# Attention stage of a graph layer: key and value products cut into halves with a pair between, gathered pairs dealt out anew over the steps, loads and statistics regrouped

## The chip, the cores and the metric

The kernel runs on one core of a Trainium2 chip. The metric is the device time of one execution in microseconds (us), the median over runs; lower is better. TensorE (PE) does the matrix products, VectorE (DVE) and ScalarE (ACT) the elementwise work, GpSimd (POOL) starts the indirect transfers and SyncE (SP) the plain ones.

## What is computed

`x` holds 2500 nodes with 512 channels. Three parts are summed and followed by a mixture of experts:

```python
xn = layernorm(x)
# graph part: 20000 edges each way, 8 relations, own weights for heads and tails
H_all = einsum('rod,nd->rno', W_rel, xn) + b_rel[:, None, :]
agg = segment_sum(H_all[rel, tails], heads, N) + segment_sum(H_all[rel + R, heads], tails, N)
gnn = relu(xn @ W_self.T + b_self + agg)
# linear attention, 8 heads
z = layernorm(xn) * ln_gamma + ln_beta
q, k, v = elu(z @ Wq.T + bq) + 1, elu(z @ Wk.T + bk) + 1, z @ Wv.T + bv
kv, ksum = einsum('hnd,hne->hde', k, v), k.sum(tokens)
mix = (q @ kv / (q . ksum + 1e-8)) @ Wo.T + bo + xn
x = x + gnn + mix
# then: top-2 routing over 8 experts, with modulation, on layernorm(x), added to x
```

(The reference passes 42500 edges to the graph part as `src`, `dst` and a type.)

## The kernel before

The nodes are 20 tiles of 128 rows. Every float32 product is made from two rounded parts of each operand, a high and a low word: for each of four 128-row pieces `k` of a weight three matmuls of 128x512, so 12 matmuls a tile. A weight piece is loaded to `Wraw`, ACT copies its high word to `Wh` (`hi_w`), DVE subtracts it for the low word `Wl` (`lo_w`).

Each engine runs its own written-out program; the order below is fixed by the code, and semaphores alone tie the engines together.

1. **Start.** SP loads `x` in groups, DVE takes mean and variance of a group (`group_stats`), POOL the root (`power`), DVE the bias `nb`, ACT normalises (`norm`, in place), PE transposes each tile (`x_tr`), ACT and DVE cut it into `xTh` and `xTl` (`x_lo`).
2. **Products.** For each of 17 weights `q` (16 relations and the self weight) and each tile `i`: 12 matmuls into one of four PSUM banks, a DVE eviction with the bias (`evict`) into one of four rows of `HS`, and a store by SP to memory (`h_heads`, `h_tails`). PE may be at most four tiles ahead of the evictions. The words of weight `q+1` are made during weight `q`, at tiles named in `hi_w` and `lo_w` calls. During `q` = 1 to 3 DVE also counts and sorts the edges (`sort_ops`, four operations a tile). From `q` = 9 on, pairs run along too.
3. **Pairs.** The sorted edges are 372 pairs of 128-row blocks. For each pair POOL starts two gathers of 128 rows (`G`, or free tiles of `xb`), ACT copies the high word (`hi_pair`), DVE builds the selector `ohr` and the low word `Gr` (`st_pre`), PE sums with four matmuls, and DVE adds the bank into `acc` (`st_add`). The first `SA` = 176 pairs go with the products, on four gather buffers; the other 196 go with the attention, on seven: the gather of pair n+7 waits until PE is done with pair n.
4. **Attention.** 44 steps of eight places `s` = 0..7. Stages overlap: A loads and transposes a tile (steps 1 to 40), B makes key and value of it (steps 2 to 21), C adds it to `kv` (steps 3 to 22), Q, U, O, V, Y make query, output and projection (steps 22 to 45, the last ones behind the loop). I call steps 0 to 21 the key/value steps and those from 22 on the query steps. `pair_of_step(it, s)` says which pair PE takes at which place; ACT and DVE prepare it two places ahead (`pair_after`). The 196 pairs are spread evenly over steps 0 to 40, four or five each.
5. **Experts.** Router, gathers of the chosen rows, products, sums. It starts only when all pairs are added and the last attention tile is out.

Two lines set how pairs lie over the steps:

```python
a, b = ((NP - SA) * t // PSTEPS for t in (it, it + 1))
places = sorted((1, 3, 5, 7, 0, 4)[:b - a])
```

Of the kernel before, what the change touches and what calls it, by code (L numbers as in the profile page):

```python
# [13 lines left out]
P = 128  # L14
N = 2500
# [16 lines left out]
PSTEPS = 41  # L32
NX = 8
NI = 16
NSL = (2 * NPAD - NX) // P + NX
EPS = 1e-5
# [33 lines left out]

def cuts(st):

    return st % 2 if st < SA else (st - SA) % 4
# [23 lines left out]

def pair_of_step(it, s):

    if not 0 <= it < PSTEPS:  # L100
        return None
    a, b = ((NP - SA) * t // PSTEPS for t in (it, it + 1))
    places = sorted((1, 3, 5, 7, 0, 4)[:b - a])
    return SA + a + places.index(s) if s in places else None


def pair_after(it, s):

    return pair_of_step(it + (s + 2) // 8, (s + 2) % 8)


FIRST = [pair_of_step(0, s) for s in range(2) if pair_of_step(0, s) is not None]
# [9 lines left out]
def build(nc, x, src, dst, et, w_all, b_all, gam_col, bet_col, insT, gate, rmod, gamw, betw, out,  # L122
          hh_d, ht_d, xn_d, tab_d):
    with ExitStack() as ctx:
# [175 lines left out]
        def zmix(i):  # L300
            places = [xb[:, j, :] for j in (12, 13, 14, 15, 21)] + [UM[:, j, :] for j in (0, 1, 2, 3, 8, 9, 10, 11)] + \
                [Wraw[:, 0, :], Wraw[:, 1, :]] + [xb[:, j, :] for j in (24, 25, 26, 27, 20)]
# [32 lines left out]

        def load_w(sp, q, k):
            wait(sp, "w_lo", KC * q + k - 1)
            sp.dma_start(Wraw[:, k % 2, :], wsrc[KC * ORDER[q] + k]).then_inc(S(f"w_raw{k % 2}"), 16)

        def hi_w(act, q, k):  # L340
            act.wait_ge(S(f"w_raw{k % 2}"), 16 * (2 * q + k // 2 + 1))
            act.activation(hi_of(q, k), Wraw[:, k % 2, :], ACT.Copy).then_inc(S("w_hi"), 1)  # L342

        def lo_w(dve, q, k):
            dve.wait_ge(S("w_hi"), KC * q + k + 1)
            dve.tensor_tensor(lo_of(q, k), Wraw[:, k % 2, :], hi_of(q, k).bitcast(F32), ALU.subtract).then_inc(S("w_lo"), 1)  # L346
# [7 lines left out]
        def _(sp):  # L354
            def load_group(g):
                a, b = 5 * g, min(5 * g + 5, NT - 1)
# [6 lines left out]
            load_group(1)  # L363
            load_b(sp, ORDER[0], 0)
            for j, v in enumerate((src, dst, et)):
                sp.dma_start(eI[:, j, 0:ECOL], v[0:ECOL * P].rearrange("(p c) -> p c", p=P)).then_inc(S("e_in"), 16)
            for k in range(2, KC):
                load_w(sp, 0, k)
            for g in (2, 3):
                load_group(g)  # L370
            sp.wait_ge(S("x_pad"), 1)
            sp.dma_start(acc[0:N - (NT - 1) * P, (NT - 1) * D:NT * D], x[(NT - 1) * P:N, :]).then_inc(S("x_in3"), 16)
# [6 lines left out]
            for q in range(NQ):  # L379
                for i in range(NT):  # L380
# [8 lines left out]
                    if i == 9:  # L389
# [27 lines left out]
            def step(it, A=None, L=None, B=None, C=None, Q=None, U=None, O=None, V=None, Y=None):  # L417
# [3 lines left out]
                if it == 0:  # L421
                    for k in range(2):
                        load_w(sp, QV, k)
                    sp.wait_ge(S("h_ev"), NT * NQ)
                    load_b(sp, WV, 0)
                    for k in range(2, KC):
# [1154 lines left out]
```

## Time and profile before

| | |
|---|---|
| median of 3 runs | 2204.32 us (2201.44 to 2204.99) |
| profiled execution | 2207.67 us, its span 2205.8 us |
| PE busy | 2009.3 us, 91% of the span |
| DVE busy | 1776.4 us, 81% |
| POOL busy | 1357.0 us, 62% |
| ACT busy | 733.7 us, 33% |
| mean granted clock of PE | 0.960 of full speed |

The span is counted from the first to the last instruction; the execution's own time lies 1.9 us above it, and 3.35 us above the median of the runs. A stage is read from the rows of its own stretch: which engine sits idle there, and what ends the wait.

### The profile page before, as it was taken

To read this page: it belongs to the slowest core of one execution; us is meant where nothing else is said; L and a number is where in the kernel's file an instruction comes from. 1 tells how busy PE (TensorE), PEld (TensorE's weight loads), DVE (VectorE), ACT (ScalarE), POOL (GpSimd) and SP (SyncE) were. 2 spreads that over 40 slices of the span, in tenths; PEclk is the share of its full clock that TensorE was granted. 3 is DMA by queue.
4 is the path that set the end of the run, shared out by engine and by line. 5 is a ranking of instruction groups with operands and counts; after the bars stand their busy time and mean duration, and the time that the engine had idled before them with its cause. 6 is when DMAs were issued, how large, how long until landed. Compare 5 with 4: busy or idle time off the path is not lost.

```text
span 2205.8 us, 29291 instructions
## 1 busy us (share of the span) xinstructions
PE 2009.3 (91%) x9264; PEld 1556.4 (71%) x9264; DVE 1776.4 (81%) x3579; ACT 733.7 (33%) x1027; POOL 1357.0 (62%) x1205
## 2 busy tenths in 40 slices
PE   5999899999999999999999968988879998648997
PEld 4878777777778888788888746666657777536882
DVE  5698988898888888788888878777889999785447
ACT  3200000000003333333333356566667776451110
POOL 1006777777717777777777778777787776005650
PEclk9999999999999999999999989999999999868995
DMA  5523222222117777787778787776666667344548
GB/s 209 183 106 120 97 100 92 87 73 92 54 43 239 248 241 231 239 245 240 234 250 243 225 233 241 230 215 211 185 207 213 207 214 176 113 155 134 163 146 291
DMA packets 175632, 398.51 MB, mean 181 GB/s; under 512 B 35752, under 2 KB 36136, under 8 KB 175480
## 3 DMA queue, kind: packets, MB, share of 16 engines
q0 software_dynamic: 77776, 220.47, 35.1%
q1 hardware_dynamic: 97704, 176.16, 22.5%
q8 instruction: 77, 1.26, 0.2%
q14 instruction: 75, 0.61, 0.1%
HBM read 283.99 MB, written 112.53 MB: 180 GB/s over the span
## 4 chain that ended last, share of the span: by engine, by line
PE 68%; DVE 17%; DMA 4%; POOL 4%; issue 4%; ACT 2%; DVEq 1%; SPq 0%; ACTq 0%; POOLq 0%
PE ps L774 16%; PE ps L776 16%; PE ps L775 16%; PE ps L804 6%; PE ps L805 5%; PE ps L796 4%; POOL G L567 2%; DVE Gr L1178 2%; POOL xb L567 2%; DVE HS L1169 2%; PE ps L862 1%; DVE G L1101 1%; DVE xTl L1178 1%; DMA G<-h_heads,tbl 1%; PE ps L989 1%
## 5 line engine op out<-in xcount | busy, mean ns | idle before, releaser
L774 PE MATMUL ps<-Wh,xTh 128*128 128x512 f32 x1600 | 643.9, 402 | 16.9 <-DVE Wl L346 10.4
L775 PE MATMUL ps<-Wl,xTh 128*128 128x512 f32 x1600 | 630.0, 394 | 0.0
L776 PE MATMUL ps<-Wh,xTl 128*128 128x512 f32 x1600 | 629.8, 394 | 0.0
L567 POOL DMA_INDIRECT G<-h_heads,tbl x366 | 457.7, 1251 | 212.9 <-issue 119.1
L542 POOL DMA_INDIRECT table_scratch<-msg x333 | 331.4, 995 | 220.9 <-DVE msg L1108 119.6
L612 ACT ACTIVATE spp<-G 128x1024 fp32r<-128x1024 f32 x232 | 245.4, 1059 | 430.8 <-PE ps L805 223.4
L774 PEld LDWEIGHTS ps<-Wh,xTh 128*128 128x128 f32 x1600 | 303.7, 190 | 86.6 <-DVE Wl L346 11.2
L776 PEld LDWEIGHTS ps<-Wh,xTl 128*128 128x128 f32 x1600 | 303.2, 189 | 65.7
L775 PEld LDWEIGHTS ps<-Wl,xTh 128*128 128x128 f32 x1600 | 303.6, 190 | 62.8
L1169 DVE TENSOR_TENSOR HS<-ps,brd 128x512 f32<-128x512 f32 x320 | 220.6, 689 | 157.2 <-PE ps L776 146.8
L1184 DVE TENSOR_TENSOR acc<-ps,acc 128x512 f32 x372 | 255.0, 686 | 69.9 <-PE ps L805 60.6
L567 POOL DMA_INDIRECT G<-h_tails,tbl x210 | 256.1, 1219 | 68.6 <-issue 57.6
L1178 DVE TENSOR_TENSOR Gr<-G,spp 128x1024 fp32r<-128x1024 f32 x232 | 283.1, 1220 | 13.7 <-ACT spp L612 13.3
L804 PE MATMUL ps<-spp,ohr 128*128 128x512 f32 x548 | 226.0, 412 | 38.6 <-DVE Gr L1178 26.3
L342 ACT ACTIVATE Wh<-Wraw 128x512 fp32r<-128x512 f32 x80 | 49.8, 624 | 564.1 <-DMA Wraw<-in_w_all 444.7
L567 POOL DMA_INDIRECT xb<-h_tails,tbl x162 | 194.1, 1198 | 52.3 <-issue 45.0
L805 PE MATMUL ps<-Gr,ohr 128*128 128x512 f32 x464 | 183.7, 396 | 0.0
L804 PEld LDWEIGHTS ps<-spp,ohr 128*128 128x128 f32 x548 | 103.8, 190 | 76.9 <-DVE Gr L1178 37.0
L796 PE MATMUL ps<-G 128*128 128x372 f16 x666 | 121.1, 322 | 0.1
L1175 DVE TENSOR_TENSOR ohr<-iotaf,tbl 128x256 fp32r<-128x256 f32 x274 | 116.2, 424 | 0.0
L1122 DVE TENSOR_SCALAR G<-G 128x128 f16<-128x128 f16 x333 | 112.6, 338 | 0.0
L804 PE MATMUL ps<-xTh,xTl 128*128 128x512 f32 x196 | 83.8, 428 | 28.3 <-DVE Gr L1178 18.7
(291 smaller groups left out, 2927.4 us busy)
## 6 DMA issues: line engine op xcount, KB each, us to landing
h_heads<-HS SPq DMA_DIRECT2D x160, 256.0 KB, 2.0
h_tails<-HS SPq DMA_DIRECT2D x160, 256.0 KB, 3.7
Wraw<-in_w_all SPq DMA_DIRECT2D x84, 256.0 KB, 4.0
xb<-xn_scratch SPq DMA_DIRECT2D x60, 256.0 KB, 4.3
G<-h_heads SPq DMA_DIRECT2D x40, 256.0 KB, 4.5
xb<-in_betw SPq DMA_DIRECT2D x32, 256.0 KB, 4.5
G<-h_heads,tbl POOLq DMA_INDIRECT x366, 4.6
table_scratch<-msg POOLq DMA_INDIRECT x333
```

Source lines behind the costliest of these rows:

```text
L542: pool.indirect_dma_start(out=tab_d, out_offset=bass.IndirectOffsetOnAxis(ap=adr[:, c:c + 1], axis=0), in_=pay[:, c, :], in_offset=None).t ...
L567: pool.indirect_dma_start(out=raw(st)[:, j, :], out_offset=None, in_=hh_d if st < SH else ht_d, in_offset=bass.IndirectOffsetOnAxis(ap=tbl ...
L612: act.activation(high(st), raw(st), ACT.Copy).then_inc(S("st_hi"), 1)
L774: a = pe.matmul(ps, lh(k), rh(k), start=first and k == 0, stop=False)
L775: a = pe.matmul(ps, lh(k), rl(k), start=False, stop=False)
L776: a = pe.matmul(ps, ll(k), rh(k), start=False, stop=k == KC - 1)
L796: a = pe.matmul(psb[5 + j][:, 0:TH], so_p[:, c % SO, j, :], so_t[:, c % SO, :], start=c == 0, stop=c == EC - 1)
L804: pe.matmul(ps, hot(st)[:, j, :], high(st)[:, j, :], start=j == 0, stop=False)
L805: a = pe.matmul(ps, hot(st)[:, j, :], low(st)[:, j, :], start=False, stop=j == 1)
L1169: dve.tensor_tensor(to, psb[i % HB][:], brd[:, q % 2, :], ALU.add).then_inc(S("h_ev"), 1)
L1178: dve.tensor_tensor(low(st), raw(st), high(st).bitcast(F32), ALU.subtract).then_inc(S("st_lo"), 1)
L1184: dve.tensor_tensor(acc[:, bass.ds(col, D)], pair_bank(st)[:], acc[:, bass.ds(col, D)], ALU.add).then_inc(S("st_ad"), 1)
```

## The change

- **Start.** `x` is loaded and its statistics are taken in groups of 2, 3, 5, 5 and 5 tiles instead of 5, 5, 5 and 5; ACT's `norm` is now by single tiles between the cuts, and PE waits for a tile, not for a group. All four pieces of the first weight are loaded at once (pieces 2 and 3 into free rows of `HS`).
- **Words spread.** In the products the words of the next weight are made at tiles 1, 5, 9 and 13 (for the first weight 6, 9, 12 and 15) on ACT, one tile later on DVE, instead of 2, 7, 12, 17 and one later.
- **Attention start.** The words of the value weight are made at places 4 and 6 of steps 0 and 1, not all four ahead of step 0. Only the key bias is loaded at once; the other biases come at step 8, and are cut at steps 16 and 17.
- **Halves.** On PE the key product is cut into two halves at places 1 and 2, the value product at places 3 and 4; a pair may stand at place 2. The sum into `kv` moves from place 0 to 3, and the eight-row side matmuls (`bw`) go one to place 0 and one to place 3, at steps 6 to 21 instead of 3 to 18.
- **Pairs.** They are prepared three places ahead (`LEAD`), and run over 43 steps with new shares: 11 in steps 0 to 3, 101 in steps 4 to 21, 6 in steps 22 and 23, and 78 in steps 24 to 42.
- **Weights of query and output** are loaded at steps 10 to 13, and 19, 20, 23, 24, instead of 4 to 7 and 19 to 22.

```diff
-PSTEPS = 41
+PSTEPS = 43
+LEAD = 3
+XG = ((0, 2), (2, 5), (5, 10), (10, 15), (15, 20))
...
+def words_at(q):
+    return (6, 9, 12, 15) if q == 0 else (1, 5, 9, 13)
...
+def pairs_before(it):
+    share = [4, 4, 6, 8] + [11] * 18 + [6, 6] + [8] * (PSTEPS - 24)
+    return SA + (NP - SA) * sum(share[:it]) // sum(share)
...
-    a, b = ((NP - SA) * t // PSTEPS for t in (it, it + 1))
-    places = sorted((1, 3, 5, 7, 0, 4)[:b - a])
-    return SA + a + places.index(s) if s in places else None
+    a, b = pairs_before(it), pairs_before(it + 1)
+    places = sorted((1, 3, 5, 7, 0, 2)[:b - a])
+    return a + places.index(s) if s in places else None
...
-    return pair_of_step(it + (s + 2) // 8, (s + 2) % 8)
+    return pair_of_step(it + (s + LEAD) // 8, (s + LEAD) % 8)
...
+        def raw_w(q, k):
+            return HS[:, k, :] if q == 0 and k >= 2 else Wraw[:, k % 2, :]
...
-                        sp.wait_ge(S("xn_ok"), g + 1)
+                        sp.wait_ge(S("xn_ok"), 5 * g + 5)
...
-                    if i % 5 == 2:
+                    if i in words_at(q):
                         wait(act, "h_pe", NT * q)
-                        hi_w(act, q + 1, i // 5)
+                        hi_w(act, q + 1, words_at(q).index(i))
...
-                if it == 0:
-                    for k in range(KC):
-                        hi_w(act, QV, k)
...
+                    if s in (4, 6) and it < 2:
+                        hi_w(act, QV, 2 * it + s // 2 - 2)
...
+                        pe.matmul(psb[2][:], onr, HSr[:, 0, :], start=True, stop=False)
+                        half(psb[2][:], QK, (0, 1), False)
+                    if s == 2 and B is not None:
+                        half(psb[2][:], QK, (2, 3), False).then_inc(S("m_k"), 1)
...
-                        proj(psb[3][:], 0, QV, "m_p1")
+                        half(psb[3][:], QV, (0, 1), True)
+                    if s == 4 and B is not None:
+                        half(psb[3][:], QV, (2, 3), True).then_inc(S("m_p1"), 1)
...
-                if i % 5 == 3:
-                    lo_w(dve, q + 1, i // 5)
+                if i - 1 in words_at(q):
+                    lo_w(dve, q + 1, words_at(q).index(i - 1))
...
-                        if st >= SA + 2:
-                            st_add(st - 2)
+                        if st >= SA + LEAD:
+                            st_add(st - LEAD)
```

What the change moves in the engines' programs, at the three places that the prediction speaks of. First ACT at the start, before: `Wh` are the high words of the first weight, `acc` the normalised tiles, `xTh` the cut of a transposed tile.

```order
2 L342 ACTIVATE Wh<-Wraw 128x512 x2
3 L600 ACTIVATE acc<-acc,nb,rs 128x512 x5
4 L342 ACTIVATE Wh<-Wraw 128x512 x2
5 L623 ACTIVATE xTh<-ps 128x4x128
6 L600 ACTIVATE acc<-acc,nb,rs 128x512 x5
7 L623 ACTIVATE xTh<-ps 128x4x128 x2
```

And ACT at the start of the changed kernel:

```order
2 L362 ACTIVATE Wh<-Wraw 128x512 x2
3 L624 ACTIVATE acc<-acc,nb,rs 128x512 x2
4 L362 ACTIVATE Wh<-HS 128x512 x2
5 L647 ACTIVATE xTh<-ps 128x4x128 x2
6 L624 ACTIVATE acc<-acc,nb,rs 128x512 x3
7 L647 ACTIVATE xTh<-ps 128x4x128
8 L624 ACTIVATE acc<-acc,nb,rs 128x512
9 L647 ACTIVATE xTh<-ps 128x4x128
```

Two tiles instead of five are normalised ahead of the first cut, and the second cut now stands ahead of the next normalisations.

Second, ACT where the products end and the attention begins, before (`Wh` are now the high words of the value weight, the 128x1024 rows those of pairs, `xb<-xb,nb` the first normalised tile of the attention):

```order
82 L342 ACTIVATE Wh<-Wraw 128x512
83 L612 ACTIVATE spp<-G 128x1024 x4
84 L342 ACTIVATE Wh<-Wraw 128x512 x4
85 L612 ACTIVATE spp<-G 128x1024
86 L635 ACTIVATE xb<-xb,nb,rs 128x512
87 L612 ACTIVATE xTh<-G 128x1024 x2
88 L612 ACTIVATE spp<-xb 128x1024 x2
89 L612 ACTIVATE xTh<-xb 128x1024
90 L635 ACTIVATE xb<-xb,nb,rs 128x512
```

and in the changed kernel:

```order
105 L635 ACTIVATE spp<-G 128x1024 x9
106 L659 ACTIVATE xb<-xb,nb,rs 128x512
107 L362 ACTIVATE Wh<-Wraw 128x512
108 L635 ACTIVATE xTh<-G 128x1024
109 L362 ACTIVATE Wh<-Wraw 128x512
110 L635 ACTIVATE xTh<-G 128x1024
111 L659 ACTIVATE xb<-xb,nb,rs 128x512
112 L362 ACTIVATE Wh<-Wraw 128x512
113 L666 ACTIVATE xb<-ps,bcol,gcol 128x128 x4
```

The four high words no longer stand together ahead of the second pair.

Last, ACT at the end of the loop of attention steps, before (L612 is the high word of a pair; L696 cuts a query tile in steps 40 to 43, L658 an output tile):

```order
527 L612 ACTIVATE xTh<-xb 128x1024
528 L687 ACTIVATE xb<-ps 128x512
529 L688 ACTIVATE xb<-ps 128x512
530 L612 ACTIVATE xTh<-xb 128x1024
531 L696 ACTIVATE xb<-ps 128x512
532 L642 ACTIVATE xb<-ps,bcol,gcol 128x128 x4
533 L649 ACTIVATE xTh<-xb 128x512
534 L653 ACTIVATE xb<-xb,mv,sd 128x512
535 L658 ACTIVATE xTh<-ps 128x512
536 L687 ACTIVATE xb<-ps 128x512
537 L688 ACTIVATE xb<-ps 128x512
538 L696 ACTIVATE xb<-ps 128x512
```

and in the changed kernel (L635 is the high word of a pair, L721 the query tile):

```order
553 L635 ACTIVATE spp<-G 128x1024
554 L712 ACTIVATE xb<-ps 128x512
555 L713 ACTIVATE xb<-ps 128x512
556 L635 ACTIVATE xTh<-G 128x1024 x2
557 L721 ACTIVATE xb<-ps 128x512
558 L635 ACTIVATE spp<-G 128x1024
559 L677 ACTIVATE xb<-xb,mv,sd 128x512
560 L635 ACTIVATE spp<-xb 128x1024
561 L682 ACTIVATE xTh<-ps 128x512
562 L635 ACTIVATE xTh<-xb 128x1024 x2
563 L721 ACTIVATE xb<-ps 128x512
```

Pairs now stand in steps 41 and 42 as well, which held none.
## Rows read from the trace of the kernel before

**Rows 1.** The page's groups of a pair on DVE: busy us, mean ns; idle before.

```profile
L1184 DVE TENSOR_TENSOR acc<-ps,acc 128x512 f32 x372 | 255.0, 686 | 69.9 <-PE ps L805 60.6
...
L1178 DVE TENSOR_TENSOR Gr<-G,spp 128x1024 fp32r<-128x1024 f32 x232 | 283.1, 1220 | 13.7 <-ACT spp L612 13.3
...
L1175 DVE TENSOR_TENSOR ohr<-iotaf,tbl 128x256 fp32r<-128x256 f32 x274 | 116.2, 424 | 0.0
```

**Rows 2.** Gathers alone in three stretches: stretch, length, busy (count), PE's clock, DMA.

```profile
1284.50:1872.00 587.50, 456.21 (x376) 0.98 0.71 213
...
1320.00:1595.00 275.00, 214.19 (x176) 1.00 0.71 218
...
1650.00:1815.00 165.00, 131.18 (x112) 1.00 0.70 212
```

**Rows 3.** What POOL waited for, 1320 to 1595: us in total, times, longest.

```profile
POOL G L567 <- PE ps L805: 8.8, 14, 1.3
...
POOL xb L567 <- PE ps L805: 4.8, 7, 1.3
```

**Rows 4.** Timeline: start us, us, engine, line, instruction [idle before <-what ended it].

```profile
1284.62 0.95 POOL L567 DMA_INDIRECT G<-h_heads,tbl  x1 [4.82 <-PE ps L805]
...
1442.41 1.22 DVE L1178 TENSOR_TENSOR xTl<-xb,xTh 128x1024 fp32r<-128x1024 f32 x1
...
1442.44 2.01 POOL L567 DMA_INDIRECT G<-h_tails,tbl  x1 [0.30 <-issue]
...
1860.92 1.66 POOL L567 DMA_INDIRECT xb<-h_tails,tbl  x1 [0.30 <-issue]
```

**Rows 5.** Timeline of the start.

```profile
6.81 3.06 DVE L1035 BATCH_NORM_STATS2 stn<-acc 128x6 f32<-128x512 f32 x5 [6.81 <-DMA acc<-in_x]
...
12.45 3.63 ACT L600 ACTIVATE acc<-acc,nb,rs 128x512 f32<-128x512 f32 x5 [3.63 <-DVE nb L1049]
...
18.87 0.79 PE L774 MATMUL ps<-Wh,xTh 128*128 128x512 f32 x1 [0.71 <-DVE xTl L1053]
...
28.86 0.80 PE L774 MATMUL ps<-Wh,xTh 128*128 128x512 f32 x1 [4.41 <-DVE xTl L1053]
...
37.51 0.47 PE L774 MATMUL ps<-Wh,xTh 128*128 128x512 f32 x1
```

**Rows 6.** PE's waits from 60 to 650 us, and two windows of all engines.

```profile
PE ps L774 <- DVE Wl L346: 10.4, 2, 6.6
...
144.00:156.00 12.00, 8.20 (x28) 6.27 (x27) 11.48 (x21) 0.00 (x0) 0.00 (x0) 0.74 0.23 86
...
264.00:276.00 12.00, 5.95 (x14) 4.70 (x15) 11.28 (x20) 0.00 (x0) 9.56 (x9) 0.58 0.36 120
```

**Rows 7.** Timeline of the sorting: two matmuls of one line, two evictions.

```profile
128.55 0.39 PE L774 MATMUL ps<-Wh,xTh 128*128 128x512 f32 x1
...
128.62 0.69 DVE L1169 TENSOR_TENSOR HS<-ps,brd 128x512 f32<-128x512 f32 x1
...
129.23 0.39 PE L774 MATMUL ps<-Wh,xTh 128*128 128x512 f32 x1
...
131.62 0.69 DVE L1169 TENSOR_TENSOR HS<-ps,brd 128x512 f32<-128x512 f32 x1
```

**Rows 8.** Timeline of the attention's start.

```profile
1276.36 0.63 ACT L342 ACTIVATE Wh<-Wraw 128x512 fp32r<-128x512 f32 x1 [4.75 <-DMA Wraw<-in_w_all]
...
1282.28 0.80 PE L804 MATMUL ps<-spp,ohr 128*128 128x512 f32 x1 [11.50 <-DVE Gr L1178]
```

**Rows 9.** All engines in a key/value stretch and in a query stretch.

```profile
1430.00:1485.00 55.00, 49.30 (x218) 34.93 (x217) 42.02 (x61) 34.04 (x52) 41.80 (x36) 1.00 0.70 210
...
1705.00:1760.00 55.00, 50.31 (x253) 40.22 (x252) 52.43 (x83) 39.45 (x61) 43.95 (x37) 1.00 0.70 213
```

**Rows 10.** Timeline of the attention's end.

```profile
1873.56 0.60 PE L838 MATMUL ps<-ident,xb 128*128 128x128 f32 x4
...
1898.06 0.42 DVE L1400 COPY br<-HS 8x512 f32<-8x512 f32 x1
```

More of the change, by code:

```diff
@@ L595, in _, with norm @@
             ch = Chain(act, "act_ch")
-            def norm(g):
-                act.wait_ge(S("nb0"), g + 1)
-                for i in range(5 * g, 5 * g + 5):
-                    a = act.activation(at(i), at(i), ACT.Identity, bias=nb[:, i:i + 1], scale=rs[:, i:i + 1])
-                a.then_inc(S("xn_ok"), 1)
+            def norm(i):
+                act.wait_ge(S("nb0"), 1 + sum(i >= a for a, _ in XG[1:]))
+                act.activation(at(i), at(i), ACT.Identity, bias=nb[:, i:i + 1], scale=rs[:, i:i + 1]).then_inc(S("xn_ok"), 1)
             def hi_pair(st):
@@ L616, in _ @@
             norm(0)
+            norm(1)
             hi_w(act, 0, 2)
@@ L698, in step @@
                         xm_part(A)
+                    if s == 5 and it == 24:
+                        hi_w(act, QO, 2)
                     if s == 6 and V is not None:
@@ L826, in _, with half @@
                         pair(st)
+            def half(ps, q, ks, first):
+                for k in ks:
+                    r = slice(k * P, (k + 1) * P)
+                    pe.matmul(ps, mxh(0)[:, r], hi_of(q, k), start=first and k == 0, stop=False)
+                    pe.matmul(ps, mxh(0)[:, r], lo_of(q, k), start=False, stop=False)
+                    a = pe.matmul(ps, mxl(0)[:, r], hi_of(q, k), start=False, stop=k == KC - 1)
+                return a
             def proj(ps, s, q, name, bias=None):
@@ L850, in step @@
                         pair(st)
-                    if s == 0 and C is not None:
+                    if s == 0 and A is not None:
+                        pe.wait_ge(S("m_z"), A + 1)
+                        wait(pe, "m_hi", A)
+                        for k in range(KC):
+                            a = pe.transpose(psb[4][:, k * P:(k + 1) * P], zz[:, k * P:(k + 1) * P], ident[:])
+                        a.then_inc(S("m_tr"), 1)
+                    if s == 3 and C is not None:
                         pe.wait_ge(S("m_k3"), C + 1)
@@ L857, in step @@
                         a.then_inc(S("m_kv"), 1)
-                    if s == 0 and 3 <= it <= 18:
-                        for c in range(2 * (it - 3), 2 * (it - 2)):
+                    if s in (0, 3) and 6 <= it <= 21:
+                        for c in (2 * (it - 6) + s // 3,):
                             e, k = c // KC, c % KC
@@ L863, in step @@
                                       start=False, stop=False, skip_group_check=True).then_inc(S("bw_used"), 1)
-                    if s == 0 and A is not None:
-                        pe.wait_ge(S("m_z"), A + 1)
-                        wait(pe, "m_hi", A)
-                        for k in range(KC):
-                            a = pe.transpose(psb[4][:, k * P:(k + 1) * P], zz[:, k * P:(k + 1) * P], ident[:])
-                        a.then_inc(S("m_tr"), 1)
                     if s == 1 and B is not None:
@@ L1308, in step @@
             def step(it, A=None, L=None, B=None, C=None, Q=None, U=None, O=None, V=None, Y=None):
-                if it == 0:
-                    for k in range(KC):
-                        lo_w(dve, QV, k)
                 for s in range(8):
```

147 lines of the change are left out of this document (79 added, 68 removed).

## The prediction

> **What bounds the kernel now.** I read the windows first, to see which engine is short in which stage, then the waits of that engine, then the timeline at the few places where a wait is long.
>
> *Start.* The first product begins at 18.87 us, the second only at 28.86, 4.41 us of it waiting for the cut of its tile, and the fourth at 37.51 [rows 5]. Until then PE does little; the first products also run at the lower clock (0.79 and 0.80 us a matmul against 0.47 at 37.51).
>
> *Products.* PE is the bound: the same line of matmul comes back every 0.68 us, so a matmul costs 0.227 us and a tile of 12 costs 2.72 [rows 7]. There are two waits for a low word `Wl`, 10.4 us in all [rows 6]. Both fall in the sorting, where DVE needs 3.0 us from eviction to eviction [rows 7]. It is behind PE there, and the last word of the next weight stands late in its program. In the two windows PE did 28 and 14 matmuls where 12 / 0.227 = 53 fit: 39 + 25 = 64 lost, or 14.5 us [rows 6]. That is more than 10.4, since the granted clock fell after each wait (0.74 and 0.58 in the windows).
>
> *Attention.* PE is not the bound. POOL is, or nearly. It starts 376 gathers from 1284.62 to 1860.92, one each 1.537 us [rows 2, 4]. In the key/value steps it waited 13.6 us in 21 waits for PE to free a buffer [rows 3]. A gather is followed by 0.3 us of issue in any case [rows 4], so 13.6 - 21 x 0.3 = 7.3 us were real. The bare price is (576.3 - 7.3) / 375 = 1.517 us. In the query steps it is 165 / 112 = 1.473 [rows 2]: no slack there. At the boundary ACT waits for the value weight (4.75 us), PE 11.50 us behind it [rows 8], and POOL 4.82 us behind PE [rows 4].
>
> *End.* The last gather starts at 1860.92. The loop's last two steps and a part of a third hold no pairs and still run to 1898.06, where the experts begin [rows 4, 10]. So work lies behind POOL's end that could lie beside POOL.
>
> **The start, part by part.** The statistics of five tiles take 3.06 us [rows 5]; two take 1.2: 1.8 us less. Five normalisations take 3.63; two take 1.5: 2.2 less. Pieces 2 and 3 no longer wait for `Wraw` to be emptied, and the group of two tiles is 0.5 MB, not 1.3, ahead of which DVE waited 6.81 us; I put 3 us on both, between 1 and 4. The first product then starts at about 18.9 - 7 = 12. It takes 5 us at the lower clock, the second and third follow. The fourth waits: ACT's row for tile 5 stands ahead of its cut, and that row needs five tiles' statistics (3.06) and a root. I get 26 us for it, against 37.51: 11.5 less. If the clock falls in this wait, 12 matmuls cost 2.4 us more. The load of piece 2 of the second weight now blocks SP from tile 4 to tile 7 of the first weight, and the stores of tiles 4 to 7 queue behind it; DVE waits for them at tiles 8 and 9. Four PSUM banks cover that; without the cover it costs 1 to 3 us. I take **10 us** for the start, 6 to 12.
>
> **Products.** The same number of operations stays on DVE; the words only come four tiles earlier, and four tiles are 10.9 us of cover against waits of 3.8 and 6.6. So these waits go. What is late next is the eviction: DVE needs 3.0 a tile and about 0.14 for words (0.6 each four to five tiles, priced like an eviction), 0.42 more than PE, over 26 and 28 tiles: 10.9 and 11.8 us. PE may run three tiles (7.5 us after an eviction's 0.7) ahead, so 3.4 and 4.3 stay as small waits for a bank, in place of 14.5. **7 us** gained; 12 if DVE has more slack than I read, 4 if the clock falls again. From `q` = 9 the earlier words put ACT's wait for `Wraw` one tile nearer to the load's issue and ahead of a pair's copy. That copy is made about a tile before PE wants it, so I take nothing. A wait like the 4.75 us of [rows 8] less a tile of cover would cost some 1 us in each of eight weights, 8 in all; the range has it.
>
> **Attention.** Four terms.
> (a) The value words no longer stop the second pair, so POOL's 4.82 becomes 0.3: 4.5 us. Steps 0 to 3 hold only 11 pairs where 19 were. With seven buffers POOL must wait for steps 2 and 3; I get 2.5 us. Net 2.
> (b) Key/value steps now hold 101 / 18 = 5.6 pairs, 11.2 gathers, 17.0 us of POOL. PE was busy 49.3 of 55 and DVE 42.0 of 55 [rows 9], or 13.4 and 11.4 of a step of 14.9 (88 pairs in 275 us at 4.78 a step, [rows 2]). The 0.83 pairs more cost PE 0.8 (four matmuls each) and DVE 1.9 (0.69 + 1.22 + 0.42 = 2.33 each, [rows 1]): 14.2 and 13.3, below 17.0. So POOL no longer waits: 7.3 us.
> (c) After the last gather, before: 1898.06 - 1860.92 = 37.1 us. From 1873.56 to 1898.06 [rows 10] lie three steps without pairs and the closing, 24.5 us for some 4.5 step lengths, 5.4 each. Two of these now hold pairs and lie beside POOL: 10.8 us.
> (d) The query steps hold 78 / 19 = 4.1 pairs: 8.2 x 1.473 = 12.1 us of POOL. DVE was busy 52.43 of 55 [rows 9], 13.4 of 14.1 us a step; less 0.67 x 2.33 it is 11.9. Two engines that close don't overlap fully. I charge 0.25 us a step, 19 steps: 4.7 us back, between 0 and 14 (0.75 a step).
> Sum: 2 + 7.3 + 10.8 - 4.7 = 15.4. Halves, the place of the `kv` sum and the side matmuls move PE work that POOL covers by 2.8 us a step; if that cover were gone (DVE or ACT late at the next key product), it would cost up to 1 us in 18 steps. The third place of lead and the later biases: nothing, hidden by the same cover.
>
> **A rule weighed against it.** A gather takes 0.95 us where DVE is out of the way, and 2.01 at 1442.44, begun just behind a low-word subtraction of 1.22 [rows 4]. The Trainium skill, "SBUF — State Buffer", section "Who interferes with whom", says that a VectorE instruction with two SBUF inputs shares its second read port with GpSimd, the later one being blocked in full, and infers that descriptor writing does not suffer from such an instruction. By that inference the gather's price would not depend on DVE and 1.517 would hold whatever the density of pairs; the trace speaks against it. By the row, the price hangs on how much of the time DVE does such work: 11.4 of 14.9 before, 13.3 of 17.0 now, 0.77 and 0.78. The part above 0.95, 1.217 - 0.95 = 0.27 [rows 2], grows by 0.005 us over 202 gathers, 1 us; I leave 1.517 and put that into the range. By the page's inference the sum below stands as it is, by the row it is 1 us less.
>
> **Sum.** 10 + 7 + 15.4 = 32.4 us. The profiled span of 2205.8 becomes 2173.4, the execution 2175.3. It lay 3.35 above the median, so in medians 2204.3 - 32.4 = 2171.9.
>
> **Rivals.**
> - *POOL keeps the whole gain.* (d) is 0, the start gives 12, the products 10: 2 + 7.3 + 10.8 + 22 = 42, 2162. For it: DVE's 11.9 is below 12.1. Against: ACT, PE and DVE wait on each other in every step.
> - *The query steps become DVE's.* At 13 us a step they cost 14 us over POOL, the attention gives 6, and with 8 and 5 for the rest the time is 2185. For it: 52.43 of 55 [rows 9]. Against: 0.67 pairs less a step.
> - *The gains only move.* Bank waits take the products' 7 and the fourth product of the start takes half of its gain, the clock down after both, and (d) takes the attention's: 2204. Nothing in the rows carries all three.
> - *Slower.* One mechanism: the gather's price in the denser stage. 376 gathers from 1.517 upward; beyond 1.603 the whole 32.4 are gone, and at 1.63 the time is 2214. For it: 2.01 is 1.06 above the free 0.95 [rows 4]. Against: mean busy time is 1.217 in the key/value steps and 1.171 in the query steps [rows 2], though DVE is busier in the latter.
>
> **Chances.** The forecast (2165 to 2180) 0.50; POOL's full gain (2152 to 2165) 0.20; query steps DVE's (2180 to 2195) 0.22; no change 0.03; slower 0.05. About 0.2%, 4.4 us, is what a measurement of this kernel can tell from none. The range 2156 to 2189 leaves out some 0.2: the low end is the first rival with 6 us more, the high end the second with 4. Faster 0.92, same 0.03, slower 0.05.
>
> **What the profile will show.** Start: the first product near 12, the fourth near 26. Products: no wait for `Wl`, small waits for evictions near 150 and 250, a clock of 1.0 there. Attention: no wait of 4.8 on POOL at the boundary, a gather each 1.52 with hardly a wait for PE in the key/value steps of 17 us, query steps of 12.4, the last gather near 1839 (1860.9 - 17 - 9.3 + 4.7), and 26 us, not 37, from it to the experts. I am wrong if POOL waits for PE in the query steps, if a gather costs over 1.55, or if PE's clock falls in the sorting.

## The result, and the profile after

The changed kernel takes 2190.47 us (median of 4 runs, 2185.88 to 2191.77) against 2203.76 us (2201.44 to 2204.99) on the same chip: a ratio of 0.9936, 95% interval 0.9923 to 0.9948. It is 13.3 us faster; 32 were forecast, and the time lies 1.5 us above the range. The profiled execution took 2191.39 us, its span is 2189.7.

The borders of the stages come first. Timeline at the start, at the first matmul on zeros that closes the products, at the last gather and at the experts' first copy (start us, us, engine, line, instruction [idle before <-what ended it]):

```profile
12.10 0.80 PE L801 MATMUL ps<-Wh,xTh 128*128 128x512 f32 x1 [1.57 <-DVE xTl L1090]
...
26.31 0.50 PE L801 MATMUL ps<-Wh,xTh 128*128 128x512 f32 x1 [2.17 <-DVE xTl L1090]
...
61.38 0.80 PE L801 MATMUL ps<-Wh,xTh 128*128 128x512 f32 x1 [3.01 <-DVE xTl L1090]
...
1250.31 1.95 PE L962 MATMUL ps<-xb 128*128 128x512 f32 x4 [1.49 <-DVE xb L1293]
...
1853.37 1.76 POOL L592 DMA_INDIRECT xb<-h_tails,tbl  x1 [0.30 <-issue]
...
1881.67 0.41 DVE L1437 COPY br<-HS 8x512 f32<-8x512 f32 x1
```

The first product begins at 12.10 us, not 18.87, and the fourth at 26.31, not 37.51 [rows 5]. The closing matmul stood at 1264.67 in the kernel before:

```profile
1264.67 1.96 PE L923 MATMUL ps<-xb 128*128 128x512 f32 x4 [1.49 <-DVE xb L1255]
```

So the products end 14.4 us earlier. The last gather starts only 7.5 us earlier than in [rows 4], the experts 16.4 us earlier than in [rows 10]. From the products' end to the experts the attention takes 631.4 us where it took 633.4: a gain of 2, not 15.4. Here is what answers to [rows 9], with the attention's start ahead of it: all engines in three stretches of 55 us (busy and count for PE, PEld, DVE, ACT, POOL, then PE's granted clock, DMA share, GB/s).

```profile
1265.00:1320.00 55.00, 40.51 (x163) 31.31 (x163) 37.49 (x55) 31.82 (x50) 30.18 (x30) 0.83 0.74 195
...
1430.00:1485.00 55.00, 47.42 (x194) 31.80 (x193) 43.37 (x63) 34.40 (x54) 44.03 (x37) 0.97 0.75 230
...
1705.00:1760.00 55.00, 53.65 (x280) 44.28 (x279) 54.24 (x87) 42.33 (x68) 39.16 (x38) 1.00 0.73 216
```

In the first stretch POOL makes 30 gathers where 36 fit. What POOL waited for, from 1240 to 1320 us, and the two longest waits in the timeline:

```profile
POOL G L592 <- PE ps L831: 12.4, 9, 6.4
POOL xb L592 <- PE ps L831: 7.6, 2, 6.0
```

```profile
1279.79 0.96 POOL L592 DMA_INDIRECT xb<-h_tails,tbl  x1 [5.98 <-PE ps L831]
...
1294.82 0.95 POOL L592 DMA_INDIRECT G<-h_tails,tbl  x1 [6.41 <-PE ps L831]
```

That is 20.0 us in 11 waits, 16.7 more than the 0.3 us of issue each: its buffers are full and PE has few pairs to empty them. I had put 2.5 there. The same stretch of the kernel before:

```profile
POOL G L567 <- PE ps L805: 8.5, 7, 4.8
POOL xb L567 <- PE ps L805: 0.3, 1, 0.3
```

8.8 us in 8 waits, 6.4 of them real. So the boundary and the first steps took 10.3 us more of POOL, where I had forecast 2 less. In the key/value steps POOL's waits are gone as forecast (3.9 us in 13 waits, nothing beyond issue), and PE has a new one. PE's waits from 1340 to 1600 us, the changed kernel and then the kernel before:

```profile
PE ps L889 <- ACT xTh L673: 20.7, 15, 4.7
PE ps L910 <- DVE xTl L1384: 6.3, 4, 2.8
```

```profile
PE ps L804 <- DVE Gr L1178: 16.2, 12, 1.8
PE ps L804 <- DVE xTl L1178: 10.2, 8, 1.4
```

Before, PE waited there for gathered rows, that is, for POOL. Now it waits in nearly every step for ACT's copy L673, before it may transpose the next tile (L889): about 1 us each time, once 4.7. L673 writes the high word of the tile of which B makes key and value; I call it the copy of the key tile.

### The profile page after: what moved, and what is told of

The parts are those of the page before. It is cut to its first block, busy times and chain, and to the rows that moved or that the text cites. A ratio compares the mean times of both kernels' runs of the same rounds, so it can differ in the third digit from the quotient of the medians.

```text
span 2189.7 us, 29310 instructions
## 1 busy us (share of the span) xinstructions
PE 2023.5 (92%) x9264; PEld 1557.0 (71%) x9264; DVE 1774.5 (81%) x3581; ACT 732.9 (33%) x1027; POOL 1337.9 (61%) x1206
## 4 chain that ended last, share of the span: by engine, by line
PE 65%; DVE 19%; POOL 5%; issue 4%; DMA 4%; ACT 3%; DVEq 0%; SPq 0%; ACTq 0%; POOLq 0%
PE ps L801 14%; PE ps L803 14%; PE ps L802 14%; PE ps L830 6%; PE ps L831 6%; PE ps L822 4%; POOL G L592 3%; DVE HS L1206 2%; POOL xb L592 2%; DVE G L1138 2%; PE ps L857 1%; DVE G L1139 1%; PE ps L859 1%; PE ps L858 1%; DMA G<-h_heads,tbl 1%
## 5 line engine op out<-in xcount | busy, mean ns | idle before, releaser
L801 PE MATMUL ps<-Wh,xTh 128*128 128x512 f32 x1440 | 579.8, 403 | 8.2 <-DVE xTl L1090 7.7
L803 PE MATMUL ps<-Wh,xTl 128*128 128x512 f32 x1440 | 565.2, 392 | 0.0
L802 PE MATMUL ps<-Wl,xTh 128*128 128x512 f32 x1440 | 565.1, 392 | 0.0
L635 ACT ACTIVATE spp<-G 128x1024 fp32r<-128x1024 f32 x232 | 245.5, 1059 | 411.3 <-PE ps L831 227.5
L801 PEld LDWEIGHTS ps<-Wh,xTh 128*128 128x128 f32 x1440 | 272.1, 189 | 74.6 <-DVE xTl L1090 9.0
L803 PEld LDWEIGHTS ps<-Wh,xTl 128*128 128x128 f32 x1440 | 271.9, 189 | 59.4
L802 PEld LDWEIGHTS ps<-Wl,xTh 128*128 128x128 f32 x1440 | 272.3, 189 | 56.1
L592 POOL DMA_INDIRECT G<-h_tails,tbl x210 | 237.2, 1130 | 87.2 <-issue 54.2
L1159 DVE TENSOR_SCALAR G<-G 128x128 f16<-128x128 f16 x333 | 111.4, 334 | 0.0
L1160 DVE TENSOR_SCALAR G<-G 128x128 f16<-128x128 f16 x333 | 106.0, 318 | 0.0
```

The costliest lines, as they stand in the source:

```text
L592: pool.indirect_dma_start(out=raw(st)[:, j, :], out_offset=None, in_=hh_d if st < SH else ht_d, in_offset=bass.IndirectOffsetOnAxis(ap=tbl ...
L635: act.activation(high(st), raw(st), ACT.Copy).then_inc(S("st_hi"), 1)
L801: a = pe.matmul(ps, lh(k), rh(k), start=first and k == 0, stop=False)
L802: a = pe.matmul(ps, lh(k), rl(k), start=False, stop=False)
L803: a = pe.matmul(ps, ll(k), rh(k), start=False, stop=k == KC - 1)
```

## The experiments

All times are medians; "gain" is the median of the kernel before on the same chip less the kernel's. The ratio's interval is about 0.0013 to either side, or 3 us. The last column is the length of the attention in the profiled execution, from the closing matmul to the experts' copy. The products' end itself differs by some 3 us between profiles of equal product code (1264.67 before, 1261.62 in e1), and a profiled execution can lie off its kernel's median: that of e5 by 7.4 us above, that of e14 by 4.6 below. So a difference of a few us in this column alone decides nothing.

| kernel | us | ratio (95%) | gain | attention |
|---|---|---|---|---|
| before | 2203.76 | | | 633.4 |
| changed | 2190.47 | 0.9936 (0.9923 to 0.9948) | 13.3 | 631.4 |
| e1 attention only | 2198.12 | 0.9976 (0.9967 to 0.9985) | 4.9 | 630.0 |
| e2 start only | 2194.41 | 0.9959 (0.9946 to 0.9973) | 8.6 | 631.9 |
| e3 old words | 2194.50 | 0.9962 (0.9949 to 0.9976) | 8.5 | 627.1 |
| e4 early pairs | 2185.74 | 0.9920 (0.9907 to 0.9934) | 17.3 | 631.0 |
| e5 old table | 2204.43 | 1.0001 (0.9992 to 1.0010) | -0.2 | 650.7 |
| e6 early pairs, value word | 2188.45 | 0.9920 (0.9905 to 0.9934) | 15.8 | 631.3 |
| e7 early pairs, biases apart | 2184.99 | 0.9916 (0.9901 to 0.9930) | 19.3 | 626.5 |
| e8 second weight's places | 2188.80 | 0.9929 (0.9915 to 0.9942) | 15.4 | 633.5 |
| e9 table only | 2215.86 | 1.0053 (1.0040 to 1.0066) | -12.3 | 646.1 |
| e10 old table, whole, sum first | 2188.54 | 0.9923 (0.9910 to 0.9936) | 15.0 | 632.2 |
| e11 whole, sum first | 2187.23 | 0.9917 (0.9904 to 0.9930) | 16.3 | 628.2 |
| e12 old table, two ahead | 2202.54 | 0.9991 (0.9981 to 1.0001) | 1.0 | 642.0 |
| e13 early pairs, whole, sum first | 2181.10 | 0.9903 (0.9888 to 0.9917) | 22.5 | 621.6 |
| e14 = e13 + e7 + e8 | 2175.85 | 0.9875 (0.9861 to 0.9889) | 27.8 | 620.0 |
| e15 old table, halves, sum first | 2188.85 | 0.9928 (0.9913 to 0.9944) | 14.8 | 632.7 |
| e16 changed, two ahead | 2186.84 | 0.9922 (0.9907 to 0.9938) | 16.8 | 631.2 |
| e17 = e14 with halves | 2176.69 | 0.9872 (0.9856 to 0.9889) | 27.2 | 624.6 |
| e18 = e17, flatter table | 2178.45 | 0.9877 (0.9860 to 0.9893) | 25.4 | 625.2 |

### Which stage gives what: e1, e2, e3

e1 is the kernel before with all edits of the attention and none else; e2 has the start alone, with

```diff
+XG = ((0, 2), (2, 5), (5, 10), (10, 15), (15, 20))
+def words_at(q):
+    return (2, 7, 12, 17)
```

and the edits of the change to the loads and normalisation. e3 is the changed kernel with

```diff
-    return (6, 9, 12, 15) if q == 0 else (1, 5, 9, 13)
+    return (6, 9, 12, 15) if q == 0 else (2, 7, 12, 17)
...
-                    if i == 8:
+                    if i == 9:
                         load_w(sp, q + 1, 3)
```

> The kernel before with the attention's part of the change alone (distribution of pairs, three places ahead, products in halves, value words spread, biases late); start and words of the product stage stay as before. Prediction's theory: this part is worth 15.4 us, so 2203.8 - 15.4 = 2188. Theory read from the trace after: it is worth only what the experts' begin moved beyond the products' end, 16.4 - 14.4 = 2 us, so 2202 (2199 to 2204), with POOL waiting some 19 us for PE in the first four steps.

> The kernel before with the start's part alone (groups of 2, 3, 5, 5 and 5 tiles, all four pieces of the first weight loaded at once, normalisation tile by tile); the later words stay at tiles 2, 7, 12, 17. Prediction's theory: 10 us, so 2194. Rival: the fourth product comes 11 us earlier but the clock falls and the sorting, in which DVE is behind PE, begins earlier too and gives a part back: 5 us, so 2199.

> The changed kernel with the words of the product stage from the second weight on back at tiles 2, 7, 12, 17 and the fourth load back at tile 9. Prediction's theory: the waits for a low word come back, 7 us: 2190.5 + 7 = 2197.5. Rival: by the trace after the products end 14.4 us earlier, of which the start alone makes 10 to 11, so the words are worth only 4: 2194.

The start alone gives 8.6 us, close to the 10 of the forecast. The old words end the products at 1258.33, 8.0 us later than 1250.31, but cost only 4.8 us of time (8.5 against 13.3): later on a part is given back. The attention's own edits give 4.9 us, not 15.4, between the two theories of e1. So the miss lies in the attention. The parts don't add up: 8.6, 4.8 and 4.9 make 18.3, the change gives 13.3. e3 has the start and the attention, and yet is no faster than the start alone (8.5 and 8.6). It also has the first weight's words at the new places, which e2 has not, and these cost something: its products end 3.0 us later than those of e2 (1258.33 against 1255.37), with a wait of PE near 61 us that e2 lacks and e8 below takes away. So the change's three parts hold a fourth, a loss of some 5 us by this sum (18.3 - 13.3), an estimate.

### The two halves of the attention's change: e5, e9

e5 puts the old table of pairs back into the changed kernel; e9 puts the new table alone into the kernel before.

```diff
-PSTEPS = 43
+PSTEPS = 41
...
-    share = [4, 4, 6, 8] + [11] * 18 + [6, 6] + [8] * (PSTEPS - 24)
+    share = [1] * PSTEPS
```

> The changed kernel with the old distribution: 4 or 5 pairs a step in 41 steps, all else as changed. Prediction's theory: the table is worth 7.3 + 10.8 - 4.7 - 2.5 = 11 us, so 2190.5 + 11 = 2201. Theory from the attention's own run (5 us for all of its parts): the thinning of steps 0 to 3 costs 16 us of idle POOL and gives back nearly all of that, so the table is worth 0 to 3 us, 2190 to 2194, and POOL's waits for PE in steps 0 to 3 are 9 us as in the kernel before, not 18.

> The kernel before with the new distribution of pairs alone (43 steps, 11 pairs in steps 0 to 3), whole products, two places ahead, biases and weights as before. Prediction's terms for the table, 7.3 + 10.8 - 4.7 - 2.5: 11 us, 2193. Theory F (the table is worth the 14 us that undoing it cost in the changed kernel, and the other edits of the attention lose them again): 2189 to 2192. Rival (the table pays only beside the other edits, since it makes POOL idle 18 us in steps 0 to 3): 2200 to 2204.

Undoing the table takes the whole gain away: it is worth 13.5 us in the changed kernel, near the 11 of the terms for it. But then the other edits of the attention must cost as much, and I had charged them at nothing. On the kernel before, the table alone is 12 us slower, against all three expectations. POOL's real waits up to step 4 are 21.7 us there (18.1 in the changed kernel, both with the wait at the products' end). PE's long wait at the boundary stays (12.40 us at 1279.94, 11.50 in [rows 8]), since all four words of the value weight still stand ahead of step 0. And a gather in the query steps is busy 1.30 us, not 1.171. How the 12 us part between these was not tested.

### What makes the key/value step longer: e10, e12, e15

All three stand on e5. e10 makes both products whole again and puts the `kv` sum back to the step's beginning; e15 keeps the halves and moves only the sum; e12 sets `LEAD = 2`. The edit of e15:

```diff
+                    if s == 0 and C is not None:
+                        pe.wait_ge(S("m_k3"), C + 1)
...
                     if s == 0 and A is not None:
...
-                    if s == 3 and C is not None:
```

> The changed kernel with the old distribution, and with the key and value products whole and the kv sum at the step's beginning as before (the side matmuls stay where the change put them). Theory G (the halves let 2 or 3 pairs of four matmuls and the kv sum stand inside the chain from key product to next key tile, which the prediction charged at nothing; it costs 0.5 us a key/value step in 18 steps): POOL's waits for PE in steps 4 to 22 fall from 25.5 to under 12 us and the time from 2204.4 to 2195. Rival H (the late weights and biases, at steps 10 to 17, make the steps of 22 us): 2203 to 2205.

> The changed kernel with the old distribution and pairs two places ahead, not three. Theory G and rival H both: no change, 2203 to 2206, since the third place lies under cover. Theory I (three places ahead put a pair's first-part copy and low subtraction ahead of the key tile's own copies on ACT and DVE and so lengthen the chain): 3 to 8 us less, 2197 to 2201.

> The changed kernel with the old distribution, products in halves, but the kv sum back at the step's beginning. It parts the 15.9 us that whole products and the kv sum's place gave together. If the halves do it (pairs inside the chain): 2200 to 2204. If the kv sum between the halves does it: 2189 to 2192.

e10 gives 15.2 us over e5 and e15 gives 15.0 (gains 15.0 and 14.8 against -0.2). So the halves cost nothing once the sum stands first: it is the place of the sum. Theory G had it in the wrong half of the edit. The timeline shows it, of e5 first, then of e15 (PE, around one step's beginning):

```profile
1398.34 0.63 PE L889 MATMUL ps<-ident,xb 128*128 128x128 f32 x4 [0.98 <-ACT xTh L673]
...
1401.05 0.50 PE L910 MATMUL ps<-HSr,xTl 128*128 128x512 f32 x1 [1.13 <-DVE xTl L1384]
...
1405.08 1.05 PE L896 MATMUL ps<-xb 128*128 128x130 f32 x8
```

```profile
1403.78 1.06 PE L890 MATMUL ps<-xb 128*128 128x130 f32 x8
1404.91 0.63 PE L896 MATMUL ps<-ident,xb 128*128 128x128 f32 x4
...
1407.63 0.50 PE L910 MATMUL ps<-HSr,xTl 128*128 128x512 f32 x1
```

In e5 PE stands idle 0.98 us until ACT has copied the key tile, transposes, and does the sum's eight matmuls (1.05 us) later, ahead of the value product. ACT makes the next copy only when the value product is done (it waits for `m_p1`), so the sum lengthens the very chain for whose end PE waits. In e15 the sum fills that gap, and the step of five pairs falls from 15.5 to 14.6 us. PE's waits from 1340 to 1600 us, e5 and then e15:

```profile
PE ps L889 <- ACT xTh L673: 15.9, 16, 1.0
PE ps L910 <- DVE xTl L1384: 9.3, 5, 3.5
```

```profile
PE ps L910 <- DVE xTl L1384: 8.2, 4, 3.5
PE ps L864 <- DVE xTl L1384: 2.3, 1, 2.3
```

Sixteen waits, 15.9 us, and nothing of them is left in e15; the gains differ by 15.0 us. (The profiled execution of e5 took 2211.78 us, 7 above its median; its waits of 1.0 us are the same in every step.) Two places of lead instead of three change nothing that can be told (1.0 against -0.2). One rival is left: the second side matmul, which the change put at place 3 too, stands ahead of the value product in all these runs (1.03 us at 1411.77 in e15). None moves it back, so what it costs is not known.

### The starved start of the attention, alone and with the rest: e4, e6, e11, e13

```diff
-    share = [4, 4, 6, 8] + [11] * 18 + [6, 6] + [8] * (PSTEPS - 24)
+    share = [9, 9, 10, 10] + [10] * 18 + [6, 6] + [8] * (PSTEPS - 24)
```

is e4, on the changed kernel. e6 also loads the value weight's third piece in step 0. e11 is the changed kernel with e10's edit, e13 has e4's and e10's.

> The changed kernel with one table changed: 19 pairs in steps 0 to 3 (4, 5, 5, 5) where it has 11, and 5.1 a step in steps 4 to 21 where it has 5.6; the query steps hold the same. Theory A (the ring of seven buffers and few pairs to empty it starve POOL for 16 to 17 us in steps 0 to 3, and POOL-bound key/value steps never win it back): the waits fall from 19 us to under 6, key/value steps take 15.4 us instead of 17, 2190.5 - 12 = 2178 (2174 to 2182). Theory B (the steps 0 to 3 are set by the late third piece of the value weight and by the chain through one key tile, and POOL's idle time there is only their shadow): the four steps grow with the pairs, and the time stays at 2188 to 2191.

> The kernel with 19 pairs in steps 0 to 3 and also the third piece of the value weight loaded in step 0 and the fourth ahead of the bias row. Theory B (the late piece holds ACT 4.2, DVE 3.9 and PE 5.4 us in step 1): 3 to 5 us faster than the 2185.7 of the early pairs, 2182. Theory A (the piece hides behind POOL, which issues without a break there once the pairs are early): within 1 us of 2185.7.

> The changed kernel with its table, but the key and value products whole and the kv sum at the step's beginning. Theory G: where 5.6 pairs a step make POOL the bound, the chain is hidden, so the halves cost little here beyond steps 2 and 3, 2187 to 2190. Rival (the change's author-side reason, pairs between halves keep POOL's buffers emptying): POOL waits come back in steps 4 to 22 and the time rises to 2194 to 2200.

> The changed kernel with 19 pairs in steps 0 to 3 and the key and value products whole, the kv sum at the step's beginning. Theory G (POOL's idle time in steps 0 to 3 and the halves' longer chain each hide the other: undoing one alone gave 4.8 and 3.2 us): together they give more than their sum, since POOL's waits fall both in steps 0 to 3 (from 18 to 6 us) and in steps 4 to 22 (from 12.6 to under 5): 2190.5 - 13 = 2177 (2174 to 2181). Rival: the two add up at most, 2182 or more.

e4 takes most of POOL's waits at the start away, as theory A said, but not the 12 us of time that it expected. POOL, 1240 to 1320 us, and then 1320 to 1620 us, of e4:

```profile
POOL G L592 <- PE ps L831: 5.5, 7, 3.0
...
POOL xb L592 <- PE ps L831: 1.4, 1, 1.4
```

```profile
POOL xb L592 <- PE ps L831: 11.3, 15, 4.8
POOL G L592 <- PE ps L831: 10.4, 15, 2.7
```

6.9 us, where the changed kernel has 20.0. But from 1320 on there are 21.7 us in 30 waits, where it has 3.9: what POOL has won it spends waiting for PE, whose step is held by the misplaced sum. The attention stays at 631.0 us. e11 alone gives 3.0 us: POOL's step of 17 us covers PE's, which is 15.5 with five pairs in e5 and by my estimate about 16 with 5.6. Both at once (e13) give 9.2 us, and the attention is 621.6 us long, 9.8 less than in the changed kernel, where the two singly made 0.4 and 3.2. The medians (4.0 and 3.0 against 9.2) point the same way but don't exclude that the two only add up. e13 missed its 2174 to 2181 by a hair. e6 is no better than e4 (2188.45), but it tests little: ACT's wait of 4.22 us for the third piece, which the changed kernel has, is gone in e4 already.

### The smaller stalls, and the mended version: e7, e8, e14, e17

e7 is e4 with the bias rows of step 8 loaded in steps 2, 3, 9 and 20. e8 is the changed kernel with

```diff
-                    if i == 4:
+                    if i == (7 if q == 0 else 4):
                         load_w(sp, q + 1, 2)
-                    if i == 8:
+                    if i == (10 if q == 0 else 8):
                         load_w(sp, q + 1, 3)
```

> The kernel with 19 pairs in steps 0 to 3 and the bias rows of step 8 loaded apart: query row in step 2, output row in step 3, experts' biases in step 9, value row in step 20. Theory C (three broadcast loads on top of the side matmuls' loads at step 8 make rows of gathers land late, PE waits 3.9 us, its clock falls, and the step takes 22.0 us instead of 15.4): the long step is gone, 3 to 6 us less, 2181. Rival: steps of key/value are bound by a chain of their own and the long step is made up by POOL's lead: 2184 to 2186.

> The changed kernel with the loads of pieces 2 and 3 of the second weight issued at tiles 7 and 10 of the first weight, when their buffers are about free, and not at tiles 4 and 8. Theory D (SyncE, waiting for a free buffer ahead of stores, holds DVE 2.1 + 1.6 us at tiles 8 and 9 and makes group 3's statistics late, PE waits 3.0 us near 61 us and its clock falls): these waits are gone and the time is 3 to 4.5 us less, 2187. Rival: the statistics are late by DVE's own work, 2189 to 2191.

> As the run before, and also the bias rows loaded apart (steps 2, 3, 9, 20) and the second weight's pieces loaded at tiles 7 and 10. By the runs so far these gave 1 and 1 to 2 us: 2174 (2171 to 2178). Rival: POOL and DMA are saturated, no gain beyond the run before.

> The changed kernel, products in halves, with the kv sum back at the step's beginning, 19 pairs in steps 0 to 3, bias rows loaded apart, second weight's pieces at tiles 7 and 10. Theory K (the kv sum belongs into the 1.0 us in which PE waits for the copy of the key tile; halves or whole matters little): as e14 within 3 us, 2173 to 2178, with no wait of PE for that copy in steps 4 to 22. Rival: the pair between the halves lets POOL run freer than whole products: 2171 or less.

e8 first. DVE's waits from 45 to 62 us in the changed kernel, for stores that stood behind a load waiting in SyncE's queue:

```profile
DVE HS L1206 <- DMA h_heads<-HS: 3.7, 2, 2.1
```

In e8 this row is gone, and the products end at 1246.95, 3.4 us earlier. The four profiles with this edit (e8, e14, e17, e18) end the products at 1243.30 to 1246.95, the eleven with the change's places at 1248.11 to 1252.25 (the changed kernel, e4 to e7, e10 to e13, e15, e16): 4.7 us between the means, and no overlap. The time of e8 itself is 2.1 us shorter, not to be told from the run's scatter. e7 shortens step 8 from 22.0 to 16.8 us (from one L889 or its like to the next) and the profiled attention by 4.5 us, but the median by only 2.0 (19.3 against 17.3): unclear. All mendings together take 2175.85 us, 27.8 less than before, and gain 14.5 more than the change. Its attention, 620.0 us, is close to the 618.0 (633.4 - 15.4) that I had forecast for the change itself. e17 has the halves and is the same within the scatter.

### Lead and the split of the pairs: e16, e18

e16 is the changed kernel with `LEAD = 2`; e18 is e17 with 89 pairs instead of 92 in steps 4 to 21 and 81 instead of 78 in steps 24 to 42.

> The changed kernel with pairs two places ahead, not three. Prediction: no change, 2190. Theory J (the new table alone on the kernel before cost 12 us: with two places PE waits for gathered rows, the low subtraction follows each landing and lies under the next gather, whose price rises from 1.05 to 1.29 us in the query steps, which POOL then bounds at 12.6 us): query steps 12.6 us, price of a gather up by 0.1 or more, and 2196 to 2202.

> As e17 with a table of 5.0 pairs a step up to step 21 (5.1 in e17) and 4.2 in the query steps (4.1). Theory L (key/value steps are POOL's at 3.0 us a pair, query steps PE's at 2.1 us a pair, so four pairs moved over gain 4 x 0.9 us): 2 to 4 us faster than e17. Rival: a query step with five pairs takes 14.2 us against 12.1, and the chip gives nothing back: within 1.5 us of e17.

Gathers alone in a key/value and a query stretch, of the changed kernel and then of e16 (busy and count):

```profile
1320.00:1595.00 275.00, 220.77 (x179) 0.98 0.73 221
1650.00:1815.00 165.00, 113.07 (x110) 1.00 0.73 217
```

```profile
1320.00:1595.00 275.00, 221.06 (x178) 0.98 0.72 221
1650.00:1815.00 165.00, 133.31 (x105) 1.00 0.70 207
```

Theory J's mechanism is there (1.27 us a gather in the query steps against 1.03, steps of 12.7 us against 12.4), its price is not: the time is no longer than the change's. With three places the gathers are shorter and POOL waits for PE instead. Theory L's 2 to 4 us did not come: e18 is within the scatter of e17.

## Why the prediction went wrong

*Start, 10 us.* Right: 8.6 alone. The first product (12.10) and the fourth (26.31) came where I said. The cost of SyncE's blocked queue, 1 to 3 us "without the cover", is real and somewhat larger: 3.7 us of DVE, then 3.01 us of PE at 61.38 with the lower clock behind it, and 4.7 us at the products' end by the profiles with and without e8's edit.

*Products, 7 us.* Half of the mechanism was right: no wait for `Wl`, and a clock of 1.0 in the sorting. The other half was not. The two small waits for evictions, 3.4 and 4.3 us, which were to take 7.7 of the 14.5, did not come; PE's waits from 60 to 650 us are

```profile
PE ps L801 <- DVE xTl L1090: 3.0, 1, 3.0
PE ps L822 <- DVE G L1160: 1.3, 3, 0.9
PE ps L801 <- DVE HS L1206: 0.3, 1, 0.3
```

and only the last is for an eviction. That the words still move the products' end by only 8.0 us, near the 7, is in part luck; 4.8 of it reaches the time.

*(a), net 2 us.* This step failed. The 4.82 us at the boundary went, but for "With seven buffers POOL must wait for steps 2 and 3; I get 2.5 us" the trace shows 16.7 us, and against the 6.4 of the kernel before it is 10.3 us more, where 2 less were forecast. I had counted the pairs and not the length of the steps that hold them: steps 2 and 3 take 17 and 16 us, with PE's clock at 0.83 from 1265 to 1320, and hold 7 pairs, which free room for 14 gathers in 33 us, where POOL would make them in 21. By the trace of the change alone this is all: 12.3 us short here and 2.0 in (c) make the 13.4 that the attention lacks, and more. But e4, which takes 12 us of these waits away, gains 4.0, since the second failed step stood behind it.

*(b), 7.3 us.* Right: POOL's real waits in the key/value steps are gone, and they take 16.9 us (17.0 forecast).

*(c), 10.8 us.* Nearly: from the last gather to the experts 28.3 us instead of 37.1, so 8.8.

*(d), -4.7 us.* The size was right, 12.4 us a query step on average; the bound was not. PE sets them: most take 12.1 us, with PE busy 53.65 of 55, and POOL waits for it, 35.8 us in 34 waits from 1620 to 1870. By my own list of signs this meant that I was wrong about the bound; the length of the step came out all the same, which is luck.

*"Halves, the place of the `kv` sum ... nothing."* The second failed step. The cover of 2.8 us a step that I counted belongs to POOL's bound; I didn't ask whether the moved sum leaves a gap in which PE waits anyway and enters the chain that ends it. The prediction's "up to 1 us in 18 steps", had the cover been gone, was near the truth, but neither the sum nor the range carried it. With the old table, where POOL is less of a bound, it costs 15.0 us (e15). In the change it costs 3 by itself (e11, about the width of its interval), and 9 together with (a) (e13).

*Lead and late biases, nothing.* Held for the lead. The biases at step 8 may cost 2 us; that stays open.

*The range.* It left out the case in which (a) eats the attention's gain: no rival of mine put a price above 2.5 us on steps 0 to 3. My rival "slower" is half there in e9, which is 12.3 us slower: the gathers got dearer, but least in the denser stage that the rival named (1.25 us against 1.217) and most in the query steps, which hold fewer pairs (1.30 against 1.171).

*The rule weighed.* A gather's price does depend on what DVE does, but not by the share of time that DVE is busy, as I had scaled it: 1.03 and 1.27 us in the query steps of two kernels that differ only in how far ahead the pairs are prepared, with DVE busy 54.2 and 52.5 of 55 us. The section on the hardware has the rows.

*Where the missing 19.1 us lie* (32.4 - 13.3): 13.4 in the attention (631.4 us against 618.0), 2.6 at the products' end (14.4 against 17), and 3 between profile and medians, since the profiled execution of before lies 3.9 us above its median on that chip, and that of the change 0.9. The last two may be one: over the three profiles with the old product code and the eleven with the change's, the products end 12.4 us apart on average, not 14.4. Of the 13.4, e13's two edits return 9.8 and e14's further ones 1.6; 2.0 stay open. What e7's and e8's edits are worth each in time is not settled; together, from e13 to e14, it is 5.3 us, with the products' end 4.8 us earlier (1243.30 against 1248.11), which is e8's part.

## What to carry to other kernels

When work is moved between stages to relieve the bound engine, count at both ends: an engine that runs a fixed number of buffers ahead starves in the thinned stage by the length of its steps, not by their number of items. Before a short piece of work is moved on an engine with slack, look at what the engine did just before and after it; if it stood in a gap that a dependency opens, it was free there, and in its new place it may lengthen the dependency that opens the gap. Such a fault can hide behind another bound, so two edits that each seem worth little are worth a try together.

## What the runs showed of the hardware

What a gather costs POOL hangs on whether it begins ahead of or behind one of DVE's low-word subtractions, not on how busy DVE is. Timeline of e16, two places in the query steps, each a gather and the low-word subtraction beside it:

```profile
1690.12 0.96 POOL L592 DMA_INDIRECT G<-h_tails,tbl  x1 [0.30 <-issue]
1690.50 1.21 DVE L1215 TENSOR_TENSOR xTl<-xb,xTh 128x1024 fp32r<-128x1024 f32 x1
...
1700.89 1.23 DVE L1215 TENSOR_TENSOR Gr<-G,xTh 128x1024 fp32r<-128x1024 f32 x1 [0.68 <-ACT xTh L635]
1701.01 1.93 POOL L592 DMA_INDIRECT xb<-h_tails,tbl  x1 [0.30 <-issue]
```

A gather that has begun 0.38 us ahead of the subtraction takes its 0.96 us. One that begins 0.12 us behind it takes 1.93: it ends 0.82 us after the subtraction does, as if it had waited it out. This is the 2.01 of [rows 4] again. It is so throughout: from 1280 to 1870 us of e16, 168 of 369 gathers begin while such a subtraction (128x1024) runs, and 158 of them end 0.8 us after it does; in the changed kernel it is 153 of 161.

The Trainium skill, "SBUF — State Buffer", section "Who interferes with whom", has the later of two such instructions blocked in full. For a gather that comes later the rows agree. For a subtraction that comes later they don't: the one at 1690.50 begins inside a gather and takes 1.21 us, and the 107 of e16 that begin inside a short gather take 1.22 on average, as do the 73 that begin outside any. The section also infers that descriptor writing does not suffer from a VectorE instruction of this kind; if a gather's time on POOL is that writing, the rows contradict it.

That the place of lead alone moves the mean from 1.03 to 1.27 us in the query steps is measured. That it does so through this phase the timelines bear out. In that stretch about the same number of gathers begin under a subtraction (40 of 109 in the changed kernel, 43 of 104 in e16), but in the changed kernel they begin 0.89 us into it on average, near its end, and take 1.16 us; in e16 they begin 0.60 us into it and take 1.46. The rest take 0.96 and 1.16. No run shifted the phase by itself.

PE's clock was low at the attention's start, where its long waits are: 0.83 from 1265 to 1320 us of the changed kernel, and 0.81 in the kernel before, against 1.00 in the query steps of both. The wait of 3.01 us at 61.38 shows the same in small: from 55 to 66 us the granted clock is 0.84 in the changed kernel and 1.00 in e8, whose longest wait there is 1.5 us. So a second cost hung on these long waits, and SyncE's moved load, which opens the one at 61.38, cost more than the wait that the profile shows: a matmul takes 0.80 us behind the 3.01 us at 61.38, where 0.50 us stands behind 2.17 at 26.31.
